# A layer-norm stage with the mean taken out on TensorE, weights loaded in rows, and two heads to an instruction

### What is the reference?

```python
def _ln_c(v, eps=1e-6):                      # over the 96 channels
    m = jnp.mean(v, axis=1, keepdims=True); s = jnp.var(v, axis=1, keepdims=True)
    return (v - m) / jnp.sqrt(s + eps)
...
crop = x[:, :, row_idx[:, None, :, None], col_idx[None, :, None, :]]   # 19 x 19 windows of 16 x 16, step 14
tok = crop.transpose(0, 2, 3, 4, 5, 1).reshape(b * n, ps * ps, c)
y = _layernorm(tok, norm1_w, norm1_b)        # over the channels again, eps 1e-5
q = (y @ wq).reshape(b * n, ps * ps, HEADS, hd_q).transpose(0, 2, 1, 3)
...
attn = jax.nn.softmax(jnp.einsum('bhnd,bhmd->bhnm', q, k) / jnp.sqrt(jnp.float32(hd_q)), axis=-1)
out = jnp.einsum('bhnm,bhmd->bhnd', attn, v)
tok = out @ wproj + tok                      # windows folded back by averages
...
x = x + _L0_conv_ref(_ln_c(x), ..., 16)
t = t + _L0_ffn_ref(_ln_t(t), L0_ffn_W1, L0_ffn_b1, L0_ffn_W2, L0_ffn_b2)
```

### What was edited?

In the norm stage one product with (identity minus 1/96) gives x less its mean straight from TensorE; ScalarE copies it to memory and squares it, from the same bank. The sums of squares of four chunks go to four groups of 32 rows, are copied out by ScalarE, and one more product spreads them to the rows where they were before. VectorE keeps the chain of roots and reciprocals and the products, which now go to a buffer of their own, XO. The order of all engines is one body for each block, in which the products of the block before stand between the sums of this one. In attention, the row maxima of two heads and the exponentials of two heads are one instruction each. In the map stage the weights of the FFN and of the convolution are loaded row by row as they lie in memory, turned by eight transposes on TensorE, and copied by VectorE.

```diff
-def norm_stage(nc, x, ident, stat_sel, bcast_sel, xhat, rnorm, nblk=B * H * W // TOK):
+def norm_stage(nc, x, ident, pick, rep, bcast_sel, xhat, rnorm, nblk=B * H * W // TOK):
...
+        XO = [sb(f"XO{i}", [C, TOK]) for i in range(2)]
         SQ = sb("SQ", [C, 4, 2 * CW])
-        STD = sb("STD", [C, CW])
+        VS = sb("VSA", [128, CW])
+        STD = sb("STD", [C, 2, CW])
...
+            def fetch(par, i):
+                b, j = where(i)
+                sp.dma_start(X[par][:, :], xv[:, b, bass.ds(j * TOK, TOK)].rearrange("c a n -> c (a n)")).then_inc(x_loaded[par], 16)
+
+            def keep(par, i):
+                b, j = where(i)
+                hold(sp, sp_passed, dve_xh, i * 8 + 8)
+                sp.dma_start(xhat[:, b, bass.ds(j * TOK, TOK)].rearrange("c a n -> c (a n)"), XO[par][:, :]).then_inc(stored[par], 16)
+                hold(sp, sp_passed, dve_rn, i + 1)
+                sp.dma_start(rv[:, b, bass.ds(j, 1), :].rearrange("c a i n -> c (a i n)"), RCP[0:NCH, 1, :]).then_inc(r_stored, 16)
+
+            sp.wait_ge(pe_cen, 8)
+            fetch(0, 2)
+            with sp.Fori(0, nblk // 2 - 2) as k:
                 for par in range(2):
                     i = k * 2 + par
...
+                    hold(sp, sp_passed, pe_cen, i * 8 + 16)
+                    fetch(1 - par, i + 3)
+                    keep(par, i)
+            for i in range(nblk - 4, nblk):
+                if i + 3 < nblk:
+                    sp.wait_ge(pe_cen, i * 8 + 16)
+                    fetch((i + 3) % 2, i + 3)
+                keep(i % 2, i)
...
+        def blocks(eng, body):
+
+            body(0, 0, 0)
+            body(1, 1, 0)
             with eng.Fori(0, nblk // 2 - 1) as k:
                 i = eng.snap(k * 2)
...
+                body(0, i + 2, k + 1)
+                body(1, i + 3, k + 1)
...
+            def spread(i, j):
+                if j == 0:
+                    pe.wait_ge(dve_parts, i + 1)
+                if j >= 2:
+                    pe.wait_ge(dve_xh, i * 8 + (j - 1))
+                for c in (2 * j, 2 * j + 1):
+                    m = T.matmul(P[0:C, B_BC + j % 2, (c % 2) * CW:(c % 2 + 1) * CW], BSEL[:, c, :], RB[:, :], start=True, stop=True)
+                m.then_inc(pe_bc, 1)
+
+            def body(par, i, k):
+                pe.wait_ge(x_loaded[par], k * 16 + 16)
+
+                def centred(j):
+                    T.matmul(P[0:C, j % 4, :], CENW[:, :], X[par][:, pair(j)], start=True, stop=True).then_inc(pe_cen, 1)
+
+                def variance(q):
+                    pe.wait_ge(act_sq, i * 8 + (2 * q + 2))
+                    for g in range(4):
+                        c = 4 * q + g
+                        m = T.matmul(P[32 * g:32 * g + 32, B_VAR, 0:CW], SSEL[:, NV - 1 - c:NV - 1 - c + 32],
+                                     SQ[:, c // 2 % 4, (c % 2) * CW:(c % 2 + 1) * CW], start=(q == 0), stop=(q == 3))
+                    m.then_inc(pe_var, 1)
                 for j in range(4):
+                    centred(j)
+                for q in range(4):
+                    variance(q)
+                    if q < 2:
+                        centred(4 + 2 * q)
+                        centred(5 + 2 * q)
+                    if not first(i, 1):
+                        spread(i - 1, 2 * q)
+                        spread(i - 1, 2 * q + 1)
+                pe.wait_ge(act_vs, i + 1)
+                T.matmul(P[0:C, B_STAT, 0:CW], REP[:, :], VS[:, :], start=True, stop=True).then_inc(pe_rep, 1)
+
+            blocks(pe, body)
+            for j in range(8):
+                spread(nblk - 1, j)
         @block.scalar
         def _(act):
             A = nc.scalar
             act.wait_ge(dve_init, 1)
+            def second_std(i):
+                act.wait_ge(dve_step, i * VSTEPS + 3)
+                if not first(i, 1):
+                    act.wait_ge(dve_rn, i)
+                A.activation(STD[:, 1, :], VR[:, :], ACT.Sqrt, bias=EPS[:, 1:2]).then_inc(act_std2, 1)
+
+            def body(par, i, k):
+                if not first(i, 2):
+                    act.wait_ge(dve_xh, i * 8 - 8)
                 for j in range(8):
+                    act.wait_ge(pe_cen, i * 8 + (j + 1))
+                    A.activation(XH[par][:, pair(j)], P[0:C, j % 4, :], ACT.Copy)
                     if j >= 4:
+                        act.wait_ge(pe_var, i * 4 + (j // 2 - 1))
+                    A.activation(SQ[:, j % 4, :], P[0:C, j % 4, :], ACT.Square).then_inc(act_sq, 1)
+                    if j == 3 and not first(i, 1):
+                        second_std(i - 1)
+                act.wait_ge(pe_var, i * 4 + 4)
+                A.activation(VS[:, :], P[:, B_VAR, 0:CW], ACT.Copy).then_inc(act_vs, 1)
+                act.wait_ge(pe_rep, i + 1)
+                A.activation(STD[:, 0, :], P[0:C, B_STAT, 0:CW], ACT.Sqrt, bias=EPS[:, 0:1]).then_inc(act_std, 1)
+
+            blocks(act, body)
+            second_std(nblk - 1)
         @block.vector
         def _(dve):
             V = nc.vector
             V.memset(EPS[:, 0:1], 1e-6)
             V.memset(EPS[:, 1:2], 1e-5)
+            dve.wait_ge(w_loaded, 80)
+            V.tensor_tensor(CENW[:, :], CENW[:, :], MEANW[:, :], ALU.subtract)
             V.tensor_copy(BSEL[:, :, :], BSEL32[:, :, :]).then_inc(dve_init, 1)
+            def body(par, i, k):
                 v0 = i * VSTEPS
                 steps = [0]
...
                     ins.then_inc(dve_step, 1)
                     dve.wait_ge(dve_step, v0 + steps[0])
+                dve.wait_ge(act_std, i + 1)
+                small(V.reciprocal(RCP[:, 0, :], STD[:, 0, :]))
+                small(V.tensor_tensor(VR[:, :], P[0:C, B_STAT, 0:CW], RCP[:, 0, :], ALU.mult))
                 small(V.tensor_tensor(VR[:, :], VR[:, :], RCP[:, 0, :], ALU.mult))
                 small(V.tensor_copy(PART[:, :], RCP[:, 0, :]))
...
                 small(V.tensor_tensor(RES[:, 1, :], RES[:, 0, :], PART[:, :], ALU.subtract))
                 V.tensor_copy(RB[64:96, :], RES[64:96, 1, :]).then_inc(dve_parts, 1)
                 assert steps[0] == VSTEPS
+                if not first(i, 2):
+                    dve.wait_ge(stored[par], k * 16)
                 for j in range(8):
                     dve.wait_ge(pe_bc, i * 8 + (j + 1))
+                    V.tensor_tensor(XO[par][:, pair(j)], XH[par][:, pair(j)], P[0:C, B_BC + j % 2, :], ALU.mult).then_inc(dve_xh, 1)
+                dve.wait_ge(act_std2, i + 1)
+                if not first(i, 1):
+                    dve.wait_ge(r_stored, i * 16)
+                V.reciprocal(RCP[:, 1, :], STD[:, 1, :]).then_inc(dve_rn, 1)
+
+            blocks(dve, body)
...
-                    for u in range(4):
-                        A.activation(PROB[:, par, u, :], P[:, B_ST[u], :], ACT.Exp, scale=DQ ** -0.5).then_inc(act_exp, 1)
+                    for u in (0, 2):
+                        A.activation(PROB[:, par, u:u + 2, :], P[:, B_ST[u]:B_ST[u] + 2, :], ACT.Exp, scale=DQ ** -0.5).then_inc(act_exp, 1)
...
             def row_max(s, n, j):
-                for u in range(4):
-                    if u % 2 == 0:
-                        dve.wait_ge(pe_s, n(s, 2 * NPOS, 2 * j + u // 2 + 1))
-                    V_.tensor_reduce(NM[:, :, 32 * u + DQ], P[:, B_S[u], :].rearrange("p (a m) -> p a m", a=2),
-                                     axis=AX.X, op=ALU.max).then_inc(dve_max, 1)
+                for i in range(2):
+                    dve.wait_ge(pe_s, n(s, 2 * NPOS, 2 * j + i + 1))
+                    V_.tensor_reduce(NM[:, :, :].rearrange("p a (u d) -> p u a d", d=32)[:, 2 * i:2 * i + 2, :, DQ],
+                                     P[:, B_S[0]:B_S[0] + 2, :].rearrange("p u (a m) -> p u a m", a=2), axis=AX.X, op=ALU.max)\
...
-            with nc.allow_non_contiguous_dma(reason="weights, once"):
-                load(DW[0:25, :], dww.rearrange("c a y x -> (a y x) c"))
-                load(W1R, w1.rearrange("n k -> k n"))
-                for f in range(3):
-                    load(W2R[:, f, :], w2[:, f * 128:(f + 1) * 128].rearrange("n k -> k n"))
+            load(DWN, dww.rearrange("(h c) a y x -> c h (a y x)", h=2))
+            load(W1N, w1.rearrange("(f n) k -> n f k", f=3))
+            load(W2N, w2)
...
+            for f in range(3):
+                M.transpose(P[0:C, f, 0:128], W1N[:, f, :], IDN[:, :])
+                M.transpose(P[:, 3 + f, 0:C], W2N[:, f * 128:(f + 1) * 128], IDN[0:C, 0:C])
+            for h in range(2):
+                t = M.transpose(P[0:25, 6, h * C:(h + 1) * C], DWN[:, h, :], IDN[0:C, 0:C])
+            t.then_inc(pe_turn, 1)
+            pe.wait_ge(dve_step, 1)
...
-            V.tensor_copy(W1Q[:, :], W1R, saturate=False)
-            V.tensor_copy(W2Q[:, :, :], W2R, saturate=False)
+            dve.wait_ge(pe_turn, 1)
+            V.tensor_copy(W1Q[:, :].rearrange("k (f n) -> k f n", f=3), P[0:C, 0:3, 0:128], saturate=False)
+            V.tensor_copy(W2Q[:, :, :], P[:, 3:6, 0:C], saturate=False)
```

(103 more changed lines are left out.)

### What did one profiled run look like?

One profiled execution on the slowest core, in us unless ns is written; L12 is line 12 of the kernel. 1 busy time (PEld: TensorE's weight loads), 2 busy tenths in 40 slices (PEclk: granted clock), 3 DMA queues, 4 the chain that ended last, 5 costly groups with the idle time before them and its releaser, 6 DMA issues.

```text
span 8928.4 us, 208174 instructions
## 1 busy us (share of the span) xinstructions
PE 7920.3 (89%) x76932; PEld 4796.9 (54%) x76932; DVE 5165.9 (58%) x9929; ACT 4663.7 (52%) x8702; POOL 2158.8 (24%) x1712
## 2 busy tenths in 40 slices
PE   7777799999999999999588989989989899899898
PEld 3333355455555555555366666666666666666665
DVE  5655677777777777777434444444444444444444
ACT  2222466666666666666255555545545555455554
POOL 0000334343434343434111111111211111112111
PEclk8888899999999999999699999999999999999999
DMA  4443344444444444444511111111111111111110
GB/s 113 120 119 105 89 98 97 98 97 98 97 98 97 100 95 101 95 103 96 58 37 41 35 41 41 39 41 35 45 41 35 41 39 41 41 35 45 41 35 24
DMA packets 480770, 612.23 MB, mean 69 GB/s; under 512 B 173262, under 2 KB 415696, under 8 KB 455316
## 3 DMA queue, kind: packets, MB, share of 16 engines
q1 hardware_dynamic: 480260, 605.46, 28.3%
HBM read 395.81 MB, written 166.64 MB: 63 GB/s over the span
## 4 chain that ended last, share of the span: by engine, by line
PE 29%; DVE 9%; ACT 8%; issue 5%; SPq 1%; DVEq 0%; ACTq 0%; DMA 0%; POOLq 0%; POOL 0%
PE P L1284 6%; PE P L1150 5%; PE P L1297 5%; PE P L1205 4%; ACT H L1357 4%; DVE H L1521 3%; PE P L1158 3%; DVE H L1514 2%; PE P L1313 2%; DVE Z L1536 2%; PE P L1124 1%; ACT Z L1382 1%; ACT L1382 1%; ACT L1345 1%; SPq L990 1%
## 5 line engine op out<-in xcount | busy, mean ns | idle before, releaser
L812 DVE TENSOR_REDUCE NM<-P 128x2 f32<-128x512 f32 x2888 | 1857.9, 685 | 564.2 <-PE P L645 558.9
L759 ACT ACTIVATE PROB<-P 128x512 f32<-128x512 f32 x2888 | 1491.1, 603 | 992.0 <-PE P L660 992.0
L1205 PE MATMUL P<-FC,XN 97*126 97x192 f32 x5408 | 1100.8, 342 | 15.7 <-ACT Y L1367 14.8
L1205 PEld LDWEIGHTS P<-FC,XN 97*126 97x126 f32 x5408 | 943.5, 196 | 168.4 <-issue 78.5
L660 PE MATMUL P<-QF,KS 32*128 32x256 f32 x11552 | 834.2, 403 | 90.8 <-DVE QF L806 90.3
L496 POOL TENSOR_TENSOR Y<-XHS,RNS 96x512 f32<-96x512 f32 x304 | 599.2, 1997 | 1226.9 <-DMA RNS<-rnorm 932.7
L660 PEld LDWEIGHTS P<-QF,KS 32*128 32x128 f32 x11552 | 525.3, 185 | 615.1 <-DVE QF L806 544.1
L1351 ACT ACTIVATE SQ<-Z 96x512 f32<-96x512 f32 x260 | 163.8, 630 | 1286.7 <-DVE Z L1501 1286.7
L668 PE MATMUL P<-PROB,V 128*32 128x256 f32 x11552 | 775.8, 386 | 1.5 <-ACT PROB L759 1.5
L1367 ACT ACTIVATE Y<-P 126x384 f32<-126x384 f32 x1352 | 705.6, 570 | 109.9 <-PE P L1205 104.3
L1091 POOL TENSOR_TENSOR T<-T,Y 96x512 f16 (+1 forms) x260 | 299.3, 1151 | 1723.3 <-DVE Y L1525 1723.3
(11 more groups left out here) (141 smaller groups left out, 12134.5 us busy)
## 6 DMA issues: line engine op xcount, KB each, us to landing
RBC<-sums SPq DMA_DIRECT2D x456, 160.0 KB, 3.1
X<-x2map SPq DMA_DIRECT2D x52, 1344.0 KB, 8.3
XHS<-xhat SPq DMA_DIRECT2D x76, 768.0 KB, 6.2
RNS<-rnorm SPq DMA_DIRECT2D x38, 1536.0 KB, 9.3
x2map<-XHS SPq DMA_DIRECT2D x76, 768.0 KB
T<-in_x SPq DMA_DIRECT2D x52, 960.0 KB
out<-T SPq DMA_DIRECT2D x52, 960.0 KB, 4.9
X<-in_x SPq DMA_DIRECT2D x32, 1536.0 KB, 13.2
```

Source lines behind the costliest of these rows:

```text
L759: A.activation(PROB[:, par, u, :], P[:, B_ST[u], :], ACT.Exp, scale=DQ ** -0.5).then_inc(act_exp, 1)
L812: V_.tensor_reduce(NM[:, :, 32 * u + DQ], P[:, B_S[u], :].rearrange("p (a m) -> p a m", a=2), axis=AX.X, op=ALU.max).then_inc(dve_max, 1)
L1205: m = M.matmul(P[0:KW, 5 + (r + 2) % 3, i * MLP:(i + 1) * MLP], xnf[:, RI * WX * w:RI * WX * w + KW], FC1[:, :], start=True, stop=True)
```

### What were the times without the change?

| what | value |
|---|---|
| time, median of three runs | 8934.74 us (8930.76 to 8935.31) |
| the profiled execution's own time | 8930.41 us |
| its span in the trace | 8928.4 us |
| mean granted TensorE clock | 0.961 of full speed |
| PE busy | 7920.3 us (89%) |
| DVE busy | 5165.9 us (58%) |
| ACT busy | 4663.7 us (52%) |
| POOL busy | 2158.8 us (24%) |

### What did the forecast say?

The prediction saw no engine full in the norm stage, where work goes round in turn, and TensorE setting the pace in most attention windows. 8935 − 370 − 53 − 30 = 8482 us; it predicted 8480 us, range 8390 to 8580.

### Faster or slower?

Change in run time: -5.5%.

The changed kernel takes 8445.55 us (median of four runs, 8436.63 to 8451.20) against 8932.75 us for the kernel before in the same comparison: a ratio of 0.9454, 95% interval 0.9438 to 0.9471, 487 us less. The profiled execution took 8441.30 us, its trace spans 8439.5 us, and the mean granted TensorE clock is 0.975 instead of 0.961.

What follows compares the result with a forecast made beforehand.

Steps and rivals of the forecast that it cites:

- its three terms: Whole kernel: 370 us less in the norm stage, 53 at the map stage's start, 30 in attention.
- Norm stage, 15.5 us a block forecast: Norm stage: a block falls from 27.3 to about 15.5 us; over 32 blocks 378 us, less some 8 of drain: 370.
- 16 x 0.63 = 10.1 us of copies and squares: Norm stage, ScalarE: a copy and a square for each of eight tiles, 10.1 us a block.
- 1.4 us of roots and the sums' copy: Norm stage, ScalarE: about 1.4 us a block, making 11.5 us with the copies and squares.
- a tail of 3 to 4 us: Norm stage, ScalarE: last square through sums, their copy, spreading product and root, not overlapped, estimated 3 to 4 us.
- VectorE's "about 12 us": Norm stage, VectorE: eight products, 5.4 us, two reciprocals of 1.74 us and small steps, about 12 us a block.
- Map stage, 53 us forecast: Start of map stage: VectorE's 65.3 us wait for weights shrinks through loading rows in runs, 53 us less.
- some 12 us: Start of map stage: weight rows loaded in runs should land in some 12 us.
- a few us for the transposes: Start of map stage: the added transposes cost a few us.
- Attention, 30 us forecast: Attention: VectorE's merged maximum helps only where TensorE waited for it, counted as 30 us; merged exponential off the path.
- The price of 0.1 us for a joined pair of maxima: Attention, VectorE: perhaps 0.1 us less for each merged pair of row maxima.
- The way to end slower: Attention: merged maxima and exponentials release TensorE later, about 0.65 us in each of 722 windows, giving back 470: 8950 us; slower 0.02.

### Why was the prediction right, and where its sizes were off?

The forecast was 453 us less, and 487 us came off; each of its three terms went the way it said, and the stretches of the two traces name them: 419 us in the norm stage (forecast 370), 44 us at the map stage's start (53), 23 us in attention (30).

**Main cause.** One block's chain of roots and reciprocals now runs beside the next block's squares and sums, where the engines took turns before. The norm stage's block fell from 27.29 to 13.82 us, and 419 of the 489 us between the two spans lie there. Before, VectorE worked 16.4 us of a block, and the rest was spent waiting for TensorE's means and for the ends of the other steps. After, VectorE works 11.2 us of a block and waits 2.6. In the changed kernel, putting the broadcast products back behind the sums cost 146 us, storing from the working buffer 347 us, the subtraction on VectorE 203 us, the sums of squares in one group of rows 103 us. These sum to 799 us, nearly twice the gain, so they are not shares of it: the parts work together. The separate buffer that is worth 347 us there took 17 us off when it was all that was added to the kernel before, and all the rest without it took only 74 us off the norm stage (896.6 to 822.8). The order alone and the subtraction on TensorE alone were not tried in the kernel before.

TensorE's clock has a part in it, which the forecast had no term for. Before, the granted clock was 0.87 in this stage, and in each block three groups of products behind a wait of 6.30 us took 2.02, 1.92 and 1.88 us where like ones took 1.03, 1.02 and 1.03 later; after, it was 1.00. These 2.7 us in each of 32 blocks make an estimated 88 us of the 419, if all of them held the block up; no run separates them. In three of the four undoings the clock fell again (to 0.81, 0.75 and 0.68), which is a part of what they cost.

**Norm stage, 15.5 us a block forecast, 13.82 measured.** The forecast took ScalarE as the engine that paces the block, with 16 x 0.63 = 10.1 us of copies and squares, 1.4 us of roots and the sums' copy, and a tail of 3 to 4 us in which it can't work. The term that was mis-sized most is the work. The copies and squares last 0.58 to 0.65 us, but start about 0.48 us apart where nothing holds them: consecutive ones overlap, and ScalarE is busy 9.21 us in a block, not 11.5. The 0.63 us came from a stretch in which each square waited for its subtraction. The tail was 1.42 + 0.76 + 0.4 = 2.6 us, and 2.03 us were in no term: a wait for the second lot of centring products, which TensorE issues behind the broadcast products and so behind VectorE's chain. ScalarE's waits are all for TensorE, which the forecast gave no price though it is busy 12.5 of the 13.8 us; 5.1 us more work there (the sums in one group of rows) made the block 3.6 us longer. So the block came out near the forecast in part because its errors have opposite signs. VectorE's "about 12 us" held (11.2).

**Map stage, 53 us forecast, 44 measured.** The weights were to land in some 12 us, a figure that no row stood behind; VectorE waited 18.5 for them, against 65.3 before, so 46.8 us came off rather than 53. The forecast names a few us for the transposes but 65.3 - 12 = 53 leaves nothing for them. The transposes and the copies out of the accumulators gave back 1.9 us before the first prepared tap and the taps themselves about 1 us more.

**Attention, 30 us forecast, 23 measured.** The price of 0.1 us for a joined pair of maxima was close: one joined instruction takes 1.22 us where two in a row took 1.29. But 257 waits at 0.1 us make 26 us, and nothing stands behind the rest of the 30. That the gain hangs on the maxima was tested: with them single again and the exponentials still joined, the stage took 3471.1 us against 3437.7. That it comes where the forecast put it is not shown. TensorE's waits for the maxima fell only from 119.4 to 101.4 us over the stage, and were 106.1 with the maxima single again, so which wait passed the rest on is open.

**The way to end slower** (joined instructions that release TensorE later, 0.65 us in each of 722 windows) did not occur: the attention stage became shorter.

### What carries over to other kernels?

When no engine is full, cut the trace at one instruction that returns every block, and ask which engine could run the next block and what it waits for. The order, the buffer and the work of one engine could each hold the whole block up here, so undoing one cost 103 to 347 us, while adding one alone, the buffer, gained 17. Price a run of like instructions by the distance of their starts, not by the duration of one. Look at the clock behind a wait: in this kernel waits of 6 to 8 us on TensorE cost twice, as idle time and as products at about half the clock after it.

### What did the runs show of the hardware that was not expected?

TensorE's granted clock moved with the order of the other engines. In the norm stage from 100 to 400 us it was 0.87 before and 1.00 after; with the old order 0.81, with the subtraction on VectorE 0.75, with the store from the working buffer 0.68. In two of these it fell behind long waits. With the store from the working buffer, after 7.81 us of waiting, eight records of the sums took 1.08 us against 0.64 and four of the centring products 3.73 us against 1.96; the granted clock from 309 to 325 us was 0.50, the 1.2 GHz level as against the 2.4 GHz one. With the subtraction on VectorE, after 3.12 us of waiting, like records took 1.08 and 3.73 us.

With the old order it fell without a long wait. In the 6.3 us before the 6.78 us of centring products TensorE's waits were 0.18 to 0.71 us each, most of them for VectorE between two broadcast products, while in the kernel after a wait of 1.08 us in each block went with a clock of 1.00. So the longest wait doesn't tell the clock. Nor does a shorter wait raise it: with the separate buffer alone in the kernel before, VectorE waited less for the store and the clock went from 0.87 to 0.80; why is open.

Where one group of rows took all sums, TensorE was busy throughout and its clock stayed at 1.00, though the kernel was 103 us slower than with four groups: a full clock does not show that TensorE's work is well arranged.
